# Causal attention stacks of both head groups and two query quarters, maxima one block ahead, accumulator in the ring

## The edit

One stack now holds both head groups, and the buffer holds two query quarters. In each batch the first 12 copies bring quarters 0 and 1 of both groups (128 KB each), and two later sets of 12 bring quarters 2 and 3 (64 KB each), once the blocks that used the place are done. From block 3 on, the maxima of the next block are spread over the first two thirds of the block before it; the maxima of blocks 2 and 3 come in blocks 0 and 1. The accumulator takes a bank of a ring of eight. The ORDER strings of all queues are new.

```diff
@@ -22,7 +22,7 @@
 HEADS, DH = 8, 32
 HG = 2
 EPS_GN, EPS_LN = 1e-6, 1e-5
-RING = 7
+RING = 8
 VECS = ["L0_bv", "L1_g", "L1_b", "L1_bq", "L1_bk", "L1_bv", "L1_bo", "L2_ln1_g", "L2_ln1_b",
         "L2_f1_g", "L2_f1_b", "L2_f2_g", "L2_f2_b", "L2_b2", "L3_g", "L3_b", "L3_bq", "L3_bk",
@@ ORDER: the order in which each queue takes the pieces of both chains @@
 ORDER = {
     "PE": (
-        "0F2eF02F4Fg02F40Fg24F02FFF3F50F24FFF5F02e6FFF0c3FFF64F024F0F2404F20F42F06FFF4F20F46FFF2F04c6FFF06FFFec0F4F0c"
+        "0F2eF60F2Fe50F2h5F02F46FFF0F24Fg02FFF3F50h2FFF30FFF75F135F0F2460F24F60F24FFF5F02F47FFF0Fc460FFF17FFFdf0F2F0e"
...
@@ -128,12 +128,15 @@
 def fills(k, places):
-    ahead = max_events(k + 2) + [("shift", k + 2)] if k + 2 < K else []
     if k == 0:
-        ahead = [("xn", 1)] + ahead
+        ahead = [("xn", 1)] + max_events(2) + [("shift", 2)]
     elif k == 1:
-        ahead = [("q2", 1)] + ahead[:2] + [("kv", 1)] + ahead[2:] + [("vt", 1)]
-    out = evenly(ahead, 0, places) if ahead else []
+        ahead = [("q2", 1)] + max_events(3) + [("shift", 3), ("kv", 1)]
+    elif k == 2:
+        ahead = [("vt", 1)]
+    else:
+        ahead = max_events(k + 1) + [("shift", k + 1)] if k + 1 < K else []
+    out = evenly(ahead, 0, places if k < 3 else 2 * places // 3) if ahead else []
     part = k // 2 - 1
     if part >= 0:
         if k % 2 == 0:
@@ -217,7 +220,7 @@
         for e in causal_schedule():
             if e[0] == "values":
                 if is_final(e):
-                    out.append((causal_name(b, e), "act", 0))
+                    out.append((causal_name(b, e), "act", 1))
             elif e[0] not in NO_UNIT:
                 out.append((causal_name(b, e), "act" if e[0] in FILLED_BY_ACT else "dve", causal_banks(e)))
     return out
@@ -228,17 +231,27 @@
     return QUARTER - max(jt * P - BLOCKS[k][1] * QUARTER, 0)
+def causal_openings():
+
+    width = {u[0]: u[2] for u in causal_units()}
+    out = [u for u in width if u[0] == "p"]
+    for b in range(B):
+        for e in causal_schedule():
+            if e[0] not in NO_UNIT and (e[0] != "values" or e[2] == 0):
+                out.append(causal_name(b, e))
+    return [(name, width[name]) for name in out]
+
+
 def ring_places(order):
-    full, causal = ([u for u in units if u[2]] for units in (full_units(), causal_units()))
-    queues = {"0123456": iter(full), "abcdefg": iter(causal)}
+    queues = {FULL_BANKS: iter([(u[0], u[2]) for u in full_units()]), CAUSAL_BANKS: iter(causal_openings())}
     place, previous = {}, {}
     holder = [None] * RING
     for ch in order:
         for banks, units in queues.items():
             if ch in banks:
                 at = banks.index(ch)
-                name, _, width = next(units)
+                name, width = next(units)
                 place[name] = at
                 before = [holder[i] for i in range(at, at + width) if holder[i]]
                 previous[name] = sorted(set(before), key=before.index)
@@ -249,7 +262,7 @@
 def weave(order, full, causal):
     for ch in order:
-        next(full if ch in "F0123456" else causal)
+        next(full if ch in "F" + FULL_BANKS else causal)
     assert next(full, None) is None and next(causal, None) is None
@@ -352,7 +365,7 @@
         an = shared("an", [P, NT, C], r_an)
         h2 = [pair(f"h2{hf}", [P, CT, HALF], at) for hf, at in enumerate((r_c, r_f))]
         cprobs = shared("cprobs", [P, STEPS, 4, QUARTER], r_c)
-        qs = shared("qs", [P, STACKS, 4, QUARTER], r_s, F32R)
+        qs = shared("qs", [P, HG, 4, 2 * QUARTER], r_s, F32R)
         hn = [pair(f"hn{i}", [P, CT, QUARTER], r_f + 4 * i * KIB) for i in range(2)]
         act2 = [pair(f"act2{i}", [P, CT, QUARTER], r_f + 4 * i * KIB) for i in range(2)]
         gelu = [shared(f"gelu{i}", [P, CT, QUARTER], r_f + (4 * i + 2) * KIB) for i in range(2)]
@@ -422,15 +435,13 @@
         def causal_probs(step, n):
             return cprobs[:, step % STEPS, :, 0:n]
-        ring = ctx.enter_context(nc.psum_tensor("ring", [P, RING + 1, HALF], F32))
-
-        acc = ring[:, RING, :]
+        ring = ctx.enter_context(nc.psum_tensor("ring", [P, RING, HALF], F32))
         weights_in = {l: sem(f"weights_in_{l}") for l in ("L0", "L1", "L2", "L3")}
         x_in = [sem(f"x_in{i}") for i in range(2)]
         y_out = sem("y_out")
-        stack_in = [sem(f"stack_in{i}") for i in range(STACKS)]
+        stack_in = [sem(f"stack_in{i}") for i in range(3)]
         shift_in = [sem(f"shift_in{i}") for i in range(2)]
         filled = {"f": sem("full_filled"), "c": sem("causal_filled")}
         hi_ready = {"f": sem("full_hi_ready"), "c": sem("causal_hi_ready")}
@@ -533,7 +544,8 @@
             return slot(f"prep.qk{l[1]}")[:, 0, :].rearrange("p (c o) -> p c o", o=C)
         def stack_done(eng, b, k):
-            eng.wait_ge(stack_in[k % STACKS], 192 * (K // STACKS * b + k // STACKS + 1))
+            qi = BLOCKS[k][1]
+            eng.wait_ge(stack_in[max(qi - 1, 0)], 192 * (b + 1))
         block = ctx.enter_context(nc.Block())
@@ -563,35 +575,37 @@
                     sp.dma_start(y_dram[b][:, :, sl], home("L3", b)[:, :, sl]).then_inc(y_out, 16)
                     yield
-            def stacks(b, k):
+            def stacks(b, q0, n):
+                wait_read(sp, f"C{b}.q2{q0 // 2}")
+                if q0:
+                    wait_filled(sp, causal_name(b, last_exp[HG * (q0 - 1) - 1]))
+                elif b:
+                    wait_filled(sp, causal_name(b - 1, last_exp[K - 1]))
+                at = (q0 % 2) * QUARTER
+                for a in range(4):
+                    for g, src in enumerate((q2[0], q2[0], q2[1])):
+                        sp.dma_start(qs[DH * g:DH * (g + 1), :, a, at:at + n].bitcast(F32),
+                                     src[DH * a:DH * (a + 1), :, q0 * QUARTER:q0 * QUARTER + n].bitcast(F32)
+                                     ).then_inc(stack_in[q0 // 2 + q0 % 2], 16)
+                    if a % 2:
+                        yield
+
+            def shifts(b, k):
                 hg, qi = BLOCKS[k]
-                wait_read(sp, f"C{b}.q2{qi // 2}")
-                if k >= STACKS:
-                    wait_filled(sp, causal_name(b, last_exp[k - STACKS]))
-                for g, src in enumerate((q2[0], q2[0], q2[1])):
-                    for a in range(4):
-                        sp.dma_start(qs[DH * g:DH * (g + 1), k % STACKS, a, :].bitcast(F32),
-                                     src[DH * a:DH * (a + 1), hg, token_quarter(qi)].bitcast(F32)
-                                     ).then_inc(stack_in[k % STACKS], 16)
-                    yield
-
-            def shifts(b, k):
+                at = (qi % 2) * QUARTER
                 wait_read(sp, f"C{b}.shift{k}")
                 for a in range(4):
-                    sp.dma_start(qs[3 * DH:3 * DH + 2, k % STACKS, a, :].bitcast(F32),
+                    sp.dma_start(qs[3 * DH:3 * DH + 2, hg, a, at:at + QUARTER].bitcast(F32),
                                  max_rows[2 * a:2 * a + 2, k % 2, :].bitcast(F32)).then_inc(shift_in[k % 2], 16)
                 yield
             def causal_chain():
                 for b in range(B):
-                    for k in range(STACKS):
-                        yield from stacks(b, k)
-                    yield from shifts(b, 0)
-                    yield from shifts(b, 1)
-                    for k in range(2, K):
+                    yield from stacks(b, 0, HALF)
+                    for k in range(K):
                         yield from shifts(b, k)
-                        if k + 2 >= STACKS and k + 2 < K:
-                            yield from stacks(b, k + 2)
+                        if k == 3 or k == 5:
+                            yield from stacks(b, k // 2 + 1, QUARTER)
             weave(ORDER["SP"], full_chain(), causal_chain())
             sp.wait_ge(y_out, 16 * NB * B)
@@ -901,6 +915,11 @@
                     last.then_inc(filled["c"], 1)
                 yield
+            def stack(k, a, rows, lo, hi):
+                hg, qi = BLOCKS[k]
+                at = (qi % 2) * QUARTER
+                return qs[0:rows, hg, a, at + lo:at + hi]
+
             def causal_max(b, e):
                 _, k, ti, _, lo, hi, two = e
                 qi = BLOCKS[k][1]
@@ -914,7 +933,7 @@
                 for i in range(4) if two == 2 else range(2):
                     o = heads(name)[:, i, 0:hi - lo] if two == 2 else slot(name)[:, i, 0:hi - lo]
                     a = i if two == 2 else 2 * two + i
-                    last = mm(o, qs[0:3 * DH, k % STACKS, a, at:at + P], ks[0:3 * DH, lo:hi], start=True, stop=not diag)
+                    last = mm(o, stack(k, a, 3 * DH, at, at + P), ks[0:3 * DH, lo:hi], start=True, stop=not diag)
                     if diag:
                         last = mm(o[:, hi - lo - P:hi - lo], mask[:, 0, :], mask[:, 1, :], start=False, stop=True)
                 last.then_inc(filled["c"], 1)
@@ -928,16 +947,17 @@
                 open_unit(name)
```

(46 more changed lines are left out.)

## The program it belongs to

```
def _L2_conv_ref(x, ...):                      # x: (4, 256, 32, 32)
    xs = x.reshape(b, c, n).transpose(0, 2, 1)
    x_ln = _ln(xs, ln1_g, ln1_b)
    q = (x_ln @ wq).reshape(b, n, HEADS, DHEAD).transpose(0, 2, 1, 3) * DHEAD ** (-0.5)
    kv = x_ln @ wkv
    k, v = (kv[..., :DHEAD], kv[..., DHEAD:])
    sim = jnp.where(causal, neg, jnp.einsum('bhid,bjd->bhij', q, k))
    attn = jax.nn.softmax(sim, axis=-1)
    out = jnp.einsum('bhij,bjd->bhid', attn, v)
    out = out.transpose(0, 2, 1, 3).reshape(b, n, INNER) @ wo
    av = _ln(out + xs, ln2_g, ln2_b)
    ff = _ln(_ln(av, ff_ln1_g, ff_ln1_b) @ ff_w1 + ff_b1, ff_ln2_g, ff_ln2_b)
    return (gelu(ff) @ ff_w2 + ff_b2 + av), as (b, c, 32, 32)

x = _L0_conv_ref(x, ...)    # softmax(Q K) V, gamma, residual
x = _L1_conv_ref(x, ...)    # group norm, attention, projection, residual
x = _L2_conv_ref(x, ...)
return _L3_conv_ref(x, ...) # as L1
```

## Where the time went without the edit

| | |
|---|---|
| time, median of 3 (lowest, highest) | 1556.02 us (1555.89, 1557.31) |
| the profiled execution's own time | 1558.38 us |
| span of the profiled execution | 1556.6 us |
| mean granted clock of TensorE | 0.928 |
| TensorE (PE) busy | 1359.5 us, 87% |
| VectorE (DVE) busy | 871.3 us, 56% |
| ScalarE (ACT) busy | 589.2 us, 38% |
| share of TensorE in the chain that ended last | 76% |
| share of the sync queue in that chain | 8% |

### Its profile

How to read it: one execution, slowest core, us unless ns; L and a number is a source line. 1 busy time by engine, 2 the same in 40 slices (tenths; PEclk the granted TensorE clock), 3 DMA queues, 4 the chain that set the end, 5 groups by cost and what they waited for, 6 DMA issues and landing times.

```text
span 1556.6 us, 22518 instructions
## 1 busy us (share of the span) xinstructions
PE 1359.5 (87%) x9152; PEld 1084.6 (70%) x9152; DVE 871.3 (56%) x1854; ACT 589.2 (38%) x877; POOL 92.3 (6%) x134
## 2 busy tenths in 40 slices
PE   6889948999998779999999849998899779899698
PEld 5778736777777657777777737776677656666586
DVE  3534436777456546766546625865655537774542
ACT  3423323353444314244435404342544323445232
POOL 0000000100000000100000000000001000011000
PEclk9889968999999869999999969999999969999799
DMA  5000010000000110000000010000000010000000
GB/s 168 1 0 1 28 42 15 17 12 1 1 1 1 38 31 22 25 25 1 1 1 1 1 41 11 22 25 15 1 1 1 14 28 25 18 14 3 14 1 27
DMA packets 27526, 27.10 MB, mean 17 GB/s; under 512 B 7329, under 2 KB 24225, under 8 KB 27425
## 3 DMA queue, kind: packets, MB, share of 16 engines
q1 hardware_dynamic: 27424, 25.67, 5.6%
HBM read 8.61 MB, written 4.19 MB: 8 GB/s over the span
## 4 chain that ended last, share of the span: by engine, by line
PE 76%; SPq 8%; DVE 8%; ACT 5%; issue 2%; DMA 1%; POOL 0%; DVEq 0%; ACTq 0%
PE ring L657 25%; PE ring L708 22%; PE ring L948 8%; SPq L573 7%; PE ring L930 5%; PE ring L700 5%; PE ring L917 4%; PE ring L857 1%; DVE part_max L1533 1%; ACT probs L1006 1%; PE ring L892 1%; PE ring L736 1%; ACT cprobs L1174 1%; DVE shift_max L1249 1%; PE ring L919 1%
## 5 line engine op out<-in xcount | busy, mean ns | idle before, releaser
L708 PE MATMUL ring<-probsT,vt 128*128 128x256 f32 x1536 | 362.2, 388 | 14.2 <-ACT probsT L1017 13.7
L708 PEld LDWEIGHTS ring<-probsT,vt 128*128 128x128 f32 x1536 | 288.0, 193 | 64.9 <-ACT probsT L1017 17.6
L1174 ACT ACTIVATE cprobs<-ring 128x1024 f32<-128x1024 f32 (+1 forms) x160 | 150.4, 940 | 269.0 <-PE ring L930 268.3
L1006 ACT ACTIVATE probs<-ring,neg_max 128x1024 f32<-128x1024 f32 x96 | 107.0, 1115 | 203.7 <-DVE neg_max L1250 92.8
L917 PE MATMUL ring<-ks,qs 96*128 96x512 f32 (+3 forms) x384 | 139.6, 442 | 46.3 <-issue 23.8
L1533 DVE TENSOR_REDUCE part_max<-ring 128x2 f32<-128x1024 f32 (+2 forms) x112 | 127.4, 1141 | 48.8 <-PE ring L919 28.7
L930 PE MATMUL ring<-qs,ks 98*128 98x256 f32 (+1 forms) x640 | 115.9, 305 | 43.3 <-DMA qs<-max_rows 37.1
L930 PEld LDWEIGHTS ring<-qs,ks 98*128 98x128 f32 x640 | 93.5, 197 | 65.4 <-DMA qs<-max_rows 38.5
L917 PEld LDWEIGHTS ring<-ks,qs 96*128 96x128 f32 x384 | 82.2, 224 | 64.2 <-issue 47.6
L1249 DVE TENSOR_REDUCE shift_max<-ring 128x1 f32<-128x1024 f32 x64 | 78.3, 1223 | 64.5 <-PE ring L657 61.8
L700 PE MATMUL ring<-consts,probs 128*128 128x128 f32 x768 | 103.4, 280 | 11.3 <-ACT probs L1006 4.2
(11 more groups left out here) (215 smaller groups left out, 2237.7 us busy)
## 6 DMA issues: line engine op xcount, KB each, us to landing
qs<-q_hi SPq DMA_DIRECT2D x256, 32.0 KB, 1.8
x<-x_dram SPq DMA_DIRECT2D x4, 1024.0 KB, 6.1
qs<-q_lo SPq DMA_DIRECT2D x128, 32.0 KB, 1.8
out_dram<-z SPq DMA_DIRECT2D x6, 512.0 KB, 2.8
qs<-max_rows SPq DMA_DIRECT2D x128, 2.0 KB
out_dram<-x SPq DMA_DIRECT2D x2, 512.0 KB, 2.8
raw_L_wv<-L_wv_dram SPq DMA_DIRECT2D x2, 256.0 KB, 5.9
raw_L_woT<-L_woT_dram SPq DMA_DIRECT2D x2, 256.0 KB, 6.2
```

The costliest lines, as they stand in the source:

```text
L708: last = mm(o[:, ct * QUARTER:(ct + 1) * QUARTER], vt[:, j, ct * P:(ct + 1) * P], probsT[:, qi % (NQ - 1), j, :], start=j == 0, stop=j == ...
L1006: A(probs[:, ti % 2, :], flat(full_name(l, b, ("s", ti))), ACT.Exp, bias=neg_max[:, ti:ti + 1], accum_out=row_sum[:, ti:ti + 1]).then_inc( ...
L1174: A(causal_probs(step, n), heads(name)[:, :, 0:n], ACT.Exp).then_inc(read_done["c", "act"], 1)
```

## Forecast, written ahead of the run

TensorE was taken as the limit over most of the run, the sync queue's stack copies at the four batch starts. 1556 - 36 (earlier exponents) - 5 (clock) + 4 (later landing) = 1519, put at 1517 us for packing, range 1485 to 1545.

## On the chip

The edit saved 4.3% of the run time.

| | before | after |
|---|---|---|
| time, median of 4 (lowest, highest) | 1555.95 us (1555.01, 1557.31) | 1489.28 us (1488.45, 1490.28) |
| span of the profiled execution | 1556.6 us | 1488.3 us |
| TensorE busy, idle | 1359.5 us, 197.1 us | 1336.5 us, 151.8 us |
| mean granted clock | 0.928 | 0.957 |
| share of the sync queue in the chain that ended last | 8% | 1% |

The ratio is 0.9571, with a 95% interval of 0.9555 to 0.9588: the kernel is 67 us faster, where 39 us were forecast. The same 9152 matmuls run in both.

What follows compares the result with a forecast made beforehand.

Steps and rivals of the forecast that it cites:

- The queue bounds the batch start: At each of four batch starts the sync queue issues 48 stack copies before the first shift's: 31 us each.
- Those 21 us stay: Batch start, first stack copy to shift row: row maxima still wait for stacks to land, so 21 us remain.
- Larger copies land later, 1 us a batch, 4 in all: Batch starts: copies of four times the size could land later, taking 1 us a batch off the gain.
- Less time at half clock, 5 us: Batch starts: the work filling the gap doesn't shrink, but less time goes at half clock, 5 us more gain.
- The order, the later maxima and the bank are worth little: Where TensorE is full its waits are small, so little gain; 1519 put at 1517 us for better packing.
- The way to a slower kernel: Later blocks, 16 in all: shifts may come late at 3 us a block, adding 48 us, for 1565; slower: 0.07.

## Looking back

### Why the prediction was right in direction and too small

The main cause is the number of copies in the sync queue ahead of the first shift of each batch: merging them from 48 to 12, with nothing else changed, gave 55 of the 67 us. This was forecast. The forecast time was 1517 us (1485 to 1545), the measured one 1489.28 us: in the range, with a gain of 67 and not 39 us.

- **The queue bounds the batch start: right.** With only the first 48 copies merged to 12, in the old order, the kernel took 1499.37 us against 1554.65 us: 55 us. With only the 48 put back in the new kernel it took 1552.27 us. The sync queue issues in order, one copy in 0.63 us, whatever its size (medians of 0.59 us for 32 KB, 0.60 for 128 KB), so the four small shift copies came only behind all 48, 31 us after the first. The Trainium skill ("DMA: Bandwidth & Descriptors", the section on the anatomy of one DMA) says that a semaphore wait happens on the issuing sequencer, before dispatch; the trace agrees, as after the change the queue issued nothing for 7.9 us in the third batch, until the rows of the shift copies were ready.
- **"Those 21 us stay": wrong, and this is the failed step.** The sum took 9 us off each batch, by keeping the 21 us from the first stack copy to the shift row of block 0 and shortening only what follows. With the copies merged alone, the four stretches from first copy to first exponents went from 139 to 90 us, 12 us each. What follows the shift row gave 35.6 us, as forecast (36); the way to the shift row gave 13.5 us, where only the 4 us of the later landing were forecast, as a loss. The 21 us themselves held 12 queued copies: TensorE takes the maxima of block 1 ahead of the shift of block 0, and they waited for the second stack. In the third batch they began 7.60 us behind the maxima of block 0, and 3.62 us with one set for both. The term is 49 us, where 36 less 4 were summed.
- **Larger copies land later, 1 us a batch, 4 in all: near right.** 128 KB landed in 2.3 us, 32 KB in 1.8 us. With the copies merged alone the first maxima of each batch began 9.5 to 9.9 us after the first copy, where it had been 8.8 to 9.0: 3.4 us more in all, which the 49 us have in them.
- **Less time at half clock, 5 us: fits in size, not shown as a gain of its own.** TensorE's busy time fell by 23 us, with the mean granted clock from 0.928 to 0.957. With the copies merged alone, 55 us less the 49 of the stretches leave 6 us. In the profiled executions the 2048 matmuls behind the first exponents of the first batch took 300.8 us of time at a clock of 0.98, where the kernel before took 306.7 us at 0.96; in the later batches this piece was 2.9 us shorter, then the same within 0.1 us. But executions vary as much by themselves: ahead of the first stack copy four of them with the same code took 186.6 to 194.6 us, at clocks of 0.95 down to 0.93. A test with matmuls whose result is not used, in the gaps of the old kernel, raised the mean clock to 0.955, and the time was 1554.51 us against 1556.21 us, the same within the interval (about 5 us, 2 to 9, with the time that the added matmuls cost given back). It does not settle the term, as its clock rose from 0.66 to 0.94 inside the four stretches and stayed at 0.96 outside them, where it took 1418.3 us against 1417.4. The Trainium skill ("TensorE: Matmul & The Clock Gate", the section on oscillation) puts the cost of throttled time at its length times one half, an estimate of 42 us for this rise (1556.6 x 0.027). That gain did not come, as the rise lay where TensorE otherwise waits for copies. Between two executions of that kernel, 1562.86 us at 0.955 and 1548.16 us at 0.965, the same rule gives an estimate of 16 us, and 14.7 were measured. So the 5 us are neither confirmed nor refuted.
- **The order, the later maxima and the bank are worth little: right without the merged copies, too small with them.** Alone they gave 0.2%, about 2 us. On top of the merged copies the two ratios, 0.9571 and 0.9641, differ by 0.7%, about 11 us (4 to 18 by the ends of the two intervals). The new order has 473 matmuls and not 320 in the four stretches and leaves 9 us of idle time there. Which of order, later maxima, merged later sets or bank gives the 11 us was not tried and stays open.
- **The way to a slower kernel, shifts that come late because they are made only one block ahead, did not come.** TensorE's waits for a shift's copies fell from 37.1 us to 1.4 us, so they are early enough.

The sum, redone with what was measured: 49 us from the stretches, some 6 us more with the copies merged alone that may hold the clock's part (its executions spread from 1494 to 1501 us), and 11 us from the rest with them: 66 of 67 us. The 6 and the 11 are differences of medians, and so they close the sum whatever their causes are.

### What to carry to other kernels

Where many copies go through one queue that issues in order, count those that stand ahead of the copy on which the chain waits, and multiply by the issue time; their size hardly mattered here (32 against 128 KB). Merge or reorder only until the queue is empty when the urgent copy is ready: with 24 copies in a set the new kernel took 1486.41 us and with 12 it took 1489.28 us, while 48 cost 55 us in the old order. When such a wait is taken away, look also for queued copies inside the part that is thought to stay. And when a change raises the mean clock, ask where: a test by added work says nothing of the stretches whose clock it did not raise.

### What the runs showed of the hardware

- A copy within the on-chip memory took 0.59 us to issue for 32 KB and 0.60 us for 128 KB, and 1.8 and 2.3 us to land; in the stretches the DMA rate was 46 or 47 GB/s with 48 copies, at a DMA share of 0.18, and 67 to 76 GB/s with 12, at 0.29 to 0.33.
- A higher granted clock gave nothing in stretches where TensorE waited for copies: raised there from 0.66 to 0.94 by added matmuls, it left the time where it was.
- Executions of one kernel differed by 14.7 us, between mean clocks of 0.955 and 0.965. Four executions of the same code, up to the first stack copy, took 186.6 to 194.6 us at 0.95 to 0.93.
- A wait that the profile puts down to "issue" can be one for copies: in the third batch of the old kernel TensorE stood idle for 3.83 us up to 917.23 us, and the last copy that it needed had been issued at 915.3 us, with 1.8 us to land.
